# Third coupling cycle beside the recurrence, and half of the similarity blocks inside the second layer's MLP

**Profiler page.** One profiled execution on the slowest core, in us unless ns is written; L12 is line 12 of the kernel. 1 busy time (PEld: TensorE's weight loads), 2 busy tenths in 40 slices (PEclk: granted clock), 3 DMA queues, 4 the chain that ended last, 5 costly groups with the idle time before them and its releaser, 6 DMA issues.

```text
span 3127.2 us, 44946 instructions
## 1 busy us (share of the span) xinstructions
PE 2449.9 (78%) x16656; PEld 1461.4 (47%) x16656; DVE 1975.8 (63%) x3475; ACT 1760.5 (56%) x2969; POOL 862.6 (28%) x452
## 2 busy tenths in 40 slices
PE   4588787886878868887788777887788887878877
PEld 2255354553545535455354443544445444454544
DVE  5546676576755767467674676736767377772755
ACT  4446556465555645566455665646655475553644
POOL 0114151141502315033150322404233041420532
PEclk9799898998989989998899988999888998889989
DMA  2001000110001001000010100001010010100110
GB/s 71 0 25 29 14 21 13 35 26 18 19 11 39 23 18 30 18 22 23 21 26 18 25 23 21 23 18 25 22 25 20 18 28 19 25 19 21 33 28 16
DMA packets 49467, 72.69 MB, mean 23 GB/s; under 512 B 6480, under 2 KB 23248, under 8 KB 48976
## 3 DMA queue, kind: packets, MB, share of 16 engines
q1 hardware_dynamic: 49232, 69.57, 8.7%
HBM read 33.90 MB, written 4.19 MB: 12 GB/s over the span
## 4 chain that ended last, share of the span: by engine, by line
PE 45%; DVE 20%; issue 17%; ACT 12%; POOL 4%; SPq 0%; DVEq 0%; DMA 0%; ACTq 0%; POOLq 0%
PE ps L547 6%; PE ps L399 5%; PE ps L668 4%; PE ps L559 3%; PE ps L630 3%; PE ps L675 3%; ACT big L783 3%; PE ps L642 3%; PE ps L620 2%; PE ps L585 2%; PE ps L586 2%; ACT L783 2%; POOL work L1545 2%; DVE den L1405 2%; PE ps L503 2%
## 5 line engine op out<-in xcount | busy, mean ns | idle before, releaser
L783 ACT ACTIVATE big<-ps 128x512 f32<-128x512 f32 x896 | 495.2, 596 | 491.5 <-PE ps L585 163.0
L1549 POOL TENSOR_TENSOR work<-work,big 128x1024 f32<-128x1024 f32 x128 | 303.8, 2374 | 1436.2 <-DVE big L1385 1426.6
L1545 POOL TENSOR_TENSOR work<-work,rden 128x1024 f32<-128x1024 f32 x128 | 245.7, 1920 | 665.2 <-DVE rden L1407 665.2
L1390 DVE TENSOR_REDUCE ssq<-big 128x16 f32<-128x1024 f32 x128 | 155.1, 1212 | 159.2 <-ACT big L783 158.8
L1553 POOL TENSOR_TENSOR work<-work,rn 128x1024 f32<-128x1024 f32 x128 | 249.4, 1948 | 10.0
L642 PE MATMUL ps<-ff,layer_w 128*128 128x128 f32 x1024 | 167.5, 315 | 78.4 <-DVE y L1412 62.3
L668 PE MATMUL ps<-work,mlp_w 128*128 128x512 f32 (+1 forms) x384 | 205.3, 669 | 25.3 <-ACT work L783 24.6
L642 PEld LDWEIGHTS ps<-ff,layer_w 128*128 128x128 f32 x1024 | 153.9, 224 | 119.3 <-issue 110.6
L1405 DVE TENSOR_REDUCE den<-work 128x8 f32<-128x1024 f32 x128 | 155.8, 1217 | 83.2 <-ACT work L783 82.9
L783 ACT ACT_TABLE_LOAD x158 | 202.7, 1283 | 2.8
L630 PEld LDWEIGHTS ps<-big,v_shift 128*64 128x64 f32 x2048 | 143.1, 147 | 110.4 <-issue 109.5
(11 more groups left out here) (214 smaller groups left out, 5352.1 us busy)
## 6 DMA issues: line engine op xcount, KB each, us to landing
v_shift<-v_win SPq DMA_DIRECT2D x240, 128.0 KB, 2.3
layer_w<-in_layers SPq DMA_DIRECT2D x64, 256.0 KB, 3.3
mlp_w<-in_mlps SPq DMA_DIRECT2D x16, 533.0 KB, 3.7
x_in<-in_x SPq DMA_DIRECT2D x8, 512.0 KB, 4.7
out<-work SPq DMA_DIRECT2D x8, 512.0 KB, 3.7
big<-in_table SPq DMA_DIRECT2D x1, 2048.0 KB, 9.9
front_w<-in_front SPq DMA_DIRECT2D x1, 1408.0 KB, 5.6
work<-in_mask SPq DMA_DIRECT2D x1, 256.0 KB, 4.0
```

The costliest lines, as they stand in the source:

```text
L783: return nc.scalar.activation(out, in_, func, **more)
L1545: add(p, p, each(rden[:, i % 2, :], P), ALU.mult).then_inc(p_norm.sem, 1)
L1549: add(rot[:, i % 2, :], rot[:, i % 2, :], rot_sin, ALU.add).then_inc(rot_sum.sem, 1)
```

**Starting point.**

| | us or share |
|---|---|
| median of 3 runs | 3128.87 |
| profiled execution, its own time | 3128.99 |
| its span in the profile | 3127.2 |
| TensorE busy | 2449.9 (78%) |
| VectorE busy | 1975.8 (63%) |
| ScalarE busy | 1760.5 (56%) |
| GpSimd busy | 862.6 (28%) |
| ScalarE table loads | 158, 202.7 us |
| chain that ended last, by engine | TensorE 45%, VectorE 20%, issue 17%, ScalarE 12%, GpSimd 4% |
| mean granted TensorE clock | 0.897 of full |

**Reference program.**

```python
# front block
xn = layernorm(x)
# (a) recurrence branch
h = ln(xn);  xxx = h + (h - shifted(h)) * ts
k, v, r = xxx @ Wk.T, xxx @ Wv.T, sigmoid(xxx @ Wr.T)
x1 = xn + r * wkv_scan(time_first, k, v)        # log-space scan over tokens
h2 = ln(x1); ...; s = x1 + rc * (relu(kc) ** 2 @ Wcv.T)
# (b) coupling branch, NUM_CYCLES = 3, each cycle needs the one before
gf = global_net(mean_over_tokens(xn)); out = xn
for _ in range(3):
    tf = sigmoid(gelu(gelu(gelu(out @ w1) @ w2) @ w3) @ w4)
    out = out + (0.1 + adaptive_range * (0.7 * gf + 0.3 * tf - 0.5) * 2) * twist(out)
x = x + s * silu(out)
# second block
xn = layernorm(x)
tq, tk = (xn @ Wq.T + bq) * inv_w + phase, (xn @ Wk.T + bk) * inv_w + phase
sim = cos(tq) @ cos(tk).T + sin(tq) @ sin(tk).T          # 1024 x 1024
s = softmax(sim / sqrt(128)) @ V @ Wo.T + bo
g = silu(two layers of (windowed attention, 8 heads, window 64; then gated-GELU MLP)(xn))
x = x + s * g
```

**Modification.** Three things move. First, the places of the front work: the k, v and r products and their copies go from places 37 to 42 to places 10 to 19, cycles one and two go from 17 and 27 to 19 and 29, the recurrence stands at places 36 to 52, and the third cycle starts at 44 instead of 51, in buffers of its own; `SECOND` moves from 61 to 55 and `OUT0` from 84 to 78. Second, blocks 0 to 7 of the next batch's similarities are computed within the second layer's tail: two after `up(2)`, six after `up(5)`, in banks 6 and 7; their order is changed so that their exponentials go to parts of the shared buffer that the MLP does not use. Third, the last output product of a layer uses bank 3 instead of 4 and does not wait for the preceding addition into y; a batch's output transposes go from before block 8 to before block 15. The front's two halves also exchange banks 6 and 7.

```diff
+        cn_bufs = (ff[:, 0, :], ff[:, 1, 0:HALF], ff[:, 1, HALF:T], ff[:, 2, :])
+        def cn_buffers(cy):
+            return cn_bufs if cy < 2 else (k_c, v_c, ff[:, 1, HALF:T], top)
...
-        WKV0 = 37
-        CYCLE_AT, SECOND, OUT0 = (17, 27, WKV0 + 14), WKV0 + 24, WKV0 + 47
+        CYCLE_AT, SECOND, OUT0 = (19, 29, 44), 55, 78
...
+        AHEAD = 8
+        SIMS = [(kt, c) for kt in (6, 7, 0, 1) for c in range(2)] + [(kt, c) for c in range(2) for kt in range(2, 6)]
+        def sim_bank(n):
+            return 6 + n % 2 if n < AHEAD else (n - AHEAD) % 4
...
# TensorE, front
-                            if cy == 2:
-                                pe.wait_ge(wkv[c].sem, wkv[c].at(b, 15))
-                            elif cy:
+                            if cy:
                                 pe.wait_ge(cycle[c].sem, cycle[c].at(b, 3 * cy))
...
# TensorE, similarities
+            def similarity(b, n):
+                kt, c = SIMS[n]
+                if n == 0:
+                    pe.wait_ge(va_sb.sem, va_sb.at(b, 2))
+                    pe.wait_ge(trig.sem, trig.at(b, 8))
+                if 2 <= n < AHEAD:
+                    pe.wait_ge(sim_exp.sem, sim_exp.at(b, n - 1))
+                if n == AHEAD + 3:
+                    pe.wait_ge(y_done.sem, y_done.at(b * LAYERS, 0))
+                if n >= AHEAD + 4:
+                    pe.wait_ge(sim_exp.sem, sim_exp.at(b, n - 3))
+                for f, (kf, qf) in enumerate([(e_b, e_a), (v_c, k_c)]):
+                    last = mm(ps[:, sim_bank(n), :], kf[:, kt * P:(kt + 1) * P], qf[:, c * HALF:(c + 1) * HALF],
+                              start=(f == 0), stop=(f == 1))
+                last.then_inc(sim_ps.sem, 1)
             def similarities(b, after):
...
+                for n in range(AHEAD if after else 0, 2 * NT):
+                    if n == 2 * NT - 1 and after:
                         finish(b)
+                    similarity(b, n)
...
# TensorE, project_out(i)
-                    if i:
+                    if 0 < i < NT - 1:
                         pe.wait_ge(y_tile.sem, y_tile.at(li, i))
                     for hp in range(PAIRS):
-                        last = mm(ps[:, 4, 0:P], wo[:, hp, :], o_ring[:, i % 2, hp, :], start=(hp == 0), stop=(hp == PAIRS - 1))
+                        last = mm(ps[:, 3 if i == NT - 1 else 4, 0:P], wo[:, hp, :], o_ring[:, i % 2, hp, :], start=(hp == 0), stop=(hp == PAIRS - 1))
...
# TensorE, a layer's tail (ScalarE likewise: after the norm's rsqrt, and after gelu(5))
                 up(2)
                 next(aside, None)
+                if ahead:
+                    similarity(b + 1, 0)
+                    similarity(b + 1, 1)
                 turn_back(1, 3)
...
                 up(5)
+                if ahead:
+                    for n in range(2, AHEAD):
+                        similarity(b + 1, n)
                 next(aside, None)
                 next(aside, None)
                 down(1, 3)
...
# ScalarE, front: order around the third cycle
+                yield from network(0)
+                yield from network(1)
+                for at, step_of, c in ((37, recurrence_exps, 0), (38, recurrence_exps, 1), (40, recurrence_ln, 0), (41, recurrence_ln, 1),
+                                       (43, recurrence_exps2, 0), (44, recurrence_exps2, 1)):
+                    yield from place.until(at)
+                    step_of(c)
+                yield from network(2)
...
# VectorE, front: order around the third cycle
+                for at, c in ((36, 0), (37, 1)):
+                    yield from place.until(at)
+                    recurrence_top(c)
+                yield from network(1)
+                for at, step_of, c in ((39, recurrence_sum, 0), (40, recurrence_sum, 1), (42, recurrence_parts, 0), (43, recurrence_parts, 1),
+                                       (44, recurrence_values, 0), (45, recurrence_values, 1), (51, recurrence_out, 0), (52, recurrence_out, 1)):
+                    yield from place.until(at)
+                    step_of(c)
+                yield from network(2)
```

More of the change, by code:

```diff
@@ L391, in turn4 @@
                 for i in range(4):
[L392 removed]
+                    last = nc.tensor.transpose(ps[:, 7 - c, i * P:(i + 1) * P], tiles(4 * c + i), ident)
                 return last
@@ L408, in block0 @@
                     turn4(c, lambda i: xn_tt[:, i, :]).then_inc(xn_ps.sem, 1)
+                for c in range(2):
+                    yield from place.until(10 + c)
+                    pe.wait_ge(xn_c.sem, xn_c.at(b, c + 1))
+                    pe.wait_ge(mixed.sem, mixed.at(b, c + 1))
+                    product(w("wk"), z_c, c).then_inc(k_ps.sem, 1)
                 yield from place.until(12)
-                pe.wait_ge(xn_c.sem, xn_c.at(b, 2))
+                pe.wait_ge(k_sb.sem, k_sb.at(b, 1))
                 pe.wait_ge(mean_done.sem, mean_done.at(b, 1))
                 mm(ps[0:64, 7, 0:1], w("gc1"), mean_c[:, :], start=True, stop=True).then_inc(gc_ps.sem, 1)
+                yield from place.until(13)
+                pe.wait_ge(k_sb.sem, k_sb.at(b, 2))
+                mm(ps[:, 6, :], w("wv"), z_c[:, cols(0)], start=True, stop=True).then_inc(v_ps.sem, 1)
                 yield from place.until(14)
@@ L415, in block0 @@
                 mm(ps[:, 7, 1:2], w("gc2", 64), g1[0:64, :], start=True, stop=True).then_inc(gc_ps.sem, 1)
+                yield from place.until(15)
+                pe.wait_ge(v_sb.sem, v_sb.at(b, 1))
+                product(w("wv"), z_c, 1).then_inc(v_ps.sem, 1)
                 yield from place.until(16)
@@ L454, in network @@
                             for h in range(2):
-                                last = mm(ps[:, 6 + c, h * 256:(h + 1) * 256], cn4_half[rows, h, :], aa[rows, 0:256], start=True, stop=True)
+                                last = mm(ps[:, 7 - c, h * 256:(h + 1) * 256], cn4_half[rows, h, :], a_n[rows, 0:256], start=True, stop=True)
                             last.then_inc(cn_ps.sem, 1)
@@ L460, in network @@
                             product(twist, xn, c).then_inc(cn_ps.sem, 1)
[L462 to L476, removed]
+                yield from network(range(CYCLES))
                 for c in range(2):
@@ L736, in layer_part, with batch @@
                 next(aside, None)
-            def batch(b, aside):
+            def batch(b, aside, more):
                 middle_part(b, aside)
                 for l in range(LAYERS):
-                    layer_part(b * LAYERS + l, b, l, aside)
+                    layer_part(b * LAYERS + l, b, l, aside, more and l + 1 == LAYERS)
                 for _ in aside:
@@ L760, in _ @@
             with pe.Fori(0, B - 1) as b:
-                batch(b, block0(b + 1))
+                batch(b, block0(b + 1), True)
                 similarities(b + 1, after=True)
-            batch(B - 1, iter(()))
+            batch(B - 1, iter(()), False)
             finish(B)
@@ L822, in block0 @@
                 fn(g2[0:32, :], ps[0:32, 7, 1:2], ACT.Gelu, bias=v("gc_b2", 32)).then_inc(gc_sb.sem, 1)
+                yield from place.until(16)
+                act.wait_ge(v_ps.sem, v_ps.at(b, 2))
+                fn(v_c[:, cols(1)], ps[:, 6, :], ACT.Copy).then_inc(v_sb.sem, 1)
                 yield from place.until(17)
@@ L825, in block0 @@
                 fn(tg[:, :], ps[:, 7, 2:3], ACT.Tanh, bias=dv("half_gc_b3"), scale=0.5).then_inc(gc_sb.sem, 1)
-                def network(cycles):
-                    for cy in cycles:
-                        at = CYCLE_AT[cy]
-                        for c in range(2):
[L830 to L846, removed]
-                            elif cy:
-                                act.wait_ge(cycle[c].sem, cycle[c].at(b, 3 * cy))
-                            fn(e_a[:, cols(c)], ps[:, 6 + c, :], ACT.Tanh, bias=dv("half_cn_b4"), scale=0.5).then_inc(cn_sb.sem, 1)
@@ L850, in block0 @@
-                yield from network((0, 1))
-                for c in range(2):
-                    yield from place.until(WKV0 + 1 + c)
-                    act.wait_ge(k_ps.sem, k_ps.at(b, c + 1))
-                    fn(k_c[:, cols(c)], ps[:, 6 + c, :], ACT.Copy).then_inc(k_sb.sem, 1)
-                for c in range(2):
-                    yield from place.until(WKV0 + 3 + c)
-                    act.wait_ge(v_ps.sem, v_ps.at(b, c + 1))
-                    fn(v_c[:, cols(c)], ps[:, 6 + c, :], ACT.Copy).then_inc(v_sb.sem, 1)
+                for n, c in enumerate((1, 0)):
+                    yield from place.until(18 + n)
+                    act.wait_ge(r_ps.sem, r_ps.at(b, n + 1))
+                    fn(r_c[:, cols(c)], ps[:, 7 - c, :], ACT.Tanh, scale=0.5).then_inc(r_sb.sem, 1)
@@ new lines, in network @@
+                def network(cy):
+                    at, (k_n, v_n, a_n, e_n) = CYCLE_AT[cy], cn_buffers(cy)
+                    for c in range(2):
+                        yield from place.until(at + 1 + c)
```

(84 more changed lines are left out.)

117 lines of the change are left out of this document (44 added, 73 removed).

**After the run.** Run time went down by 1.3%.

| | before | after |
|---|---|---|
| median, us | 3127.88 (3126.59 to 3129.8, 4 runs) | 3087.59 (3080.2 to 3090.52, 4 runs) |
| ratio of the times, 95% interval | | 0.9867 (0.9847 to 0.9887) |
| span in the profile, us | 3127.2 | 3083.1 |
| TensorE / VectorE / ScalarE busy, us | 2449.9 / 1975.8 / 1760.5 | 2422.4 / 1998.4 / 1726.7 |
| ScalarE table loads | 158, 202.7 us | 128, 164.2 us |

The account below looks back on a forecast made before the run. TensorE was taken to bound the similarities standing alone, the chain through VectorE and ScalarE the second layer's MLP; 3129 - 92 (tail) + 21 (given back) - 14 (first layer's end) = 3044 us, predicted as 3045, range 2995 to 3100.

Parts of the forecast that it names:

- the idle of the second layer's tail: Second layer's MLP: TensorE's 14.3 us of waits fall to about 0.5 + 0.6 us, 13 us less in seven passes, 92 us.
- The first half of this step: Second layer's tail: moving reduction, sines and table switches out leaves the last batch's idle, 0.5 + 4.0 + 1.5 us, before blocks.
- the first layer's end: TensorE busy 27.42 of 40.00 us there; with cycle three begun beside the recurrence, 2 us less a pass, 14 us.
- what is given back: Second layer's last attention steps: reduction and sines join VectorE's own work there, costing 3 us a pass, 21 us.
- The strongest way to the other side: Every attention step: denser front work delays VectorE and ScalarE, 14 us a pass, ending near 3140 us; chance of slower 0.08.

**Why the prediction was right in direction, and why the gain was half.**

The main cause of the faster time is the new order of the front work, together with the free bank for the last output product of a layer: with these, and all sixteen similarity blocks behind both layers, the kernel took 3092.0 us against 3129.0 before, 37 of the 40 us. The two were not tried apart. The prediction expected the gain from less idle time of TensorE. What the new order did was to move the idle time out of the tails into the attention steps (684.2 us in all, against 677.3 before), while the same 16656 products took 43.6 us less (2406.3 against 2449.9 us of busy time). The whole change, with blocks in the tail, has 660.7 us of idle and 2422.4 us of busy time: 16.6 us of its gain are idle time and 27.5 us are faster products. Its busy time at the lower clock level, 1.2 GHz, is 448.2 us, against 493.5 before. The prediction had no term for this, so that the change was as clearly faster as it was rests in good part on luck. Why more of the busy time fell into the higher clock was not isolated.

Of what the blocks in the tail earn, most was lost at once, because the output transposes had moved behind them: with the transposes put before block 12 instead of 15 the kernel took 3064.4 us instead of 3087.6.

- The prediction expected the idle of the second layer's tail to shrink from 14.3 us to 1.1 us, reading the last batch (which has no front work beside it) as the model. That held: 32.01 of 32.60 us are busy, and the wait for the normalised tile is 0.59 us. The first half of this step held by itself too: without blocks in it, the tail had 5.6 us of idle where 6.0 were reckoned, 4.02 of them ahead of the normalised tile. Tail and blocks together fell by 17.5 us a pass where 13 were forecast; the rest is TensorE's clock, granted 0.96 in the tail instead of 0.81, so its products there and behind took 4.2 us less. That term was too small.
- It gave the first layer's end 2 us a pass. It was 7.0 us. It gave nothing for the first batch's front, which runs alone, and that fell by 9.2 us. With cycle three beside the recurrence, the k, v and r products early and the last output product in its own bank, several things changed at once; which of them did it was not tried.
- The step that failed is what is given back, "3 us a pass, 21 us". It was 19.9 us a pass, 139 us: 10.1 in the first layer's attention steps, 6.6 in the second's, 3.1 in the middle part. Three parts of it were isolated. (1) The reduction and the sines are no cheaper in the steps: with them five places later, in the tail again, the second layer's steps fell by 16.6 us and the tail grew by 14.6, and the kernel took 3083.3 us. The rise of 6.6 us is these 16.6 less 10.0 us of other front work that now stands before the second layer's steps. (2) The k products stood ahead of the next tile's projection in TensorE's order and held it 5.2 us for z_c, their input: with them behind it, the kernel took 3065.9 us, 22 us less. (3) The output transposes before block 15 instead of 8 let VectorE copy x_mid, turn its loop and load x too late, 3.1 us a pass: before block 12 the kernel is 23 us faster.
- The strongest way to the other side was given as denser front work that costs 14 us a pass, through waits of half a microsecond or more in some 18 steps and late copies at the batch's turn. The late copies came true, and the size was passed, but the steps did not lose evenly: of a pass's sixteen stretches from one tile's projection to the next (means of seven passes), nine became shorter, and five grew by 5.1 to 8.8 us each. The gains were larger as well, so the time did not reach 3140 us.
- The range, 2995 to 3100 us, held the time; the likeliest time, 3045 us, was 43 us too low. By the stages of the profiled execution, more was gained than forecast by 40 us (tails and blocks, seven passes of 4.3 us, and the start), by 35 us (the first layer's end, 5 us a pass) and by 2 us (the last pass), and 118 us more were given back. That is 41 us; the other 2 us are the distance of this execution, 3085.2 us, from the median. Large errors of opposite sign cancelled in part.

The eight blocks alone, on the old order of the front work, all behind the last up product, brought 3.3 us (3125.7): where the tail's holes come from the front work itself, blocks that need its end cannot fill them. Part of the rise in the first layer's last three steps (38.6 to 45.1 us), where VectorE's busy time rose from 35.5 to 41.8 us, may be the recurrence beside the cycles; this was not isolated by a run.

**What to carry to other kernels.**

When side work is moved out of a stage, price the stage that receives it with the same care: where the receiver is itself held by that engine, the move is an exchange (16.6 us against 14.6 us here), and what it does to the order of waits and to the clock decides. Add up busy and idle time apart before naming a cause: here the idle time of a pass stayed at 77 us while its places changed. In an engine's own order a piece that may wait must stand behind whatever feeds the next stage. And when work is put ahead of a batch's end, keep the steps that end the batch (last use, copy, next load, turn of the loop) early enough to stay hidden.

**What the runs showed of the hardware.**

- VectorE was idle for 3.68 us between the last copy of a loop pass and the first instruction of the next (the row with "issue" above), though the value products that this instruction needs ended some 2.8 us before it. In the last pass, to which no jump leads back, the same place showed only 0.82 us, spent on the value product:

```profile
2820.00 0.69 DVE L1399 COPY x_mid<-x_in 128x1024 f32<-128x1024 f32 x1
2821.52 0.17 DVE L1405 RECIPROCAL rden_att<-ps 128x1 f32<-128x1 f32 x1 [0.82 <-PE ps L577]
```

  The jump back is thus a cost of some 3 us per pass that is hidden only where the engine would wait anyway. In the trace of this kernel the time from the compare-and-branch at the loop's end to the engine's next instruction was 4.2 to 4.5 us on VectorE and 3.0 to 3.1 us on ScalarE at each of the six jumps back; the seventh time, when the loop ends and the branch is not taken, ScalarE went on after 0.08 us. The Trainium skill, page "Runtime: NRT & Kernel Launch", section "Instruction fetch mechanics", says that a taken branch to a target outside the fetched pages stalls the engine until the page has come. The trace agrees with that: on the DMA queue that carries instructions, two packets of 8 KB start 1.2 to 1.3 and 2.4 to 2.6 us after VectorE's branch at each of the six jumps, and none within 3 us of the branch that is not taken. Which engine a packet is for is not shown.
- The same 98 products of an attention step took 10.77 us of TensorE at a granted clock of 1.00 and 12.41 us at 0.86, in two kernels that differ only in the steps before. Time saved by a wait removed can so return as a slower clock a step later.
- The four executions of the changed kernel took 3080.2, 3085.2, 3090.0 and 3090.5 us at a mean granted clock of 0.900, 0.898, 0.895 and 0.896: a spread of 10 us within one kernel, in which the shorter ones have the higher clock.
